# Shared-expert units of all blocks placed among the routing steps; last layer's routing weights spread by DMA

### Which function is being tuned?

```python
# first mixture: 16 experts of width 64, top 2 of 16 within the best 2 of 4 groups, and a shared expert
scores = softmax(xf @ gate_w.T); orig = scores; scores = scores + gate_b
...                                    # keep 2 groups, then top 2 experts
combine = (one_hot(idx, E) * weights[..., None]).sum(1)
h = silu(xf @ We1[e] + be1[e]) * (xf @ We3[e] + be3[e])
y = sum_e combine[:, e] * (h @ We2[e] + be2[e])
z = silu(xf @ ws1 + bs1) * (xf @ ws3 + bs3) @ ws2 + bs2
x = x + tanh(g_ffn[0]) * (y + z)
# second mixture: 8 experts of width 512, top 2
for e in range(8):
    a = gelu(layernorm(xf, ln_w[e], ln_b[e]) @ fc1_w[e] + fc1_b[e])
    out = out + (a @ fc2_w[e] + fc2_b[e]) * comb[:, e:e + 1]
```

### Which lines change?

The shared units of the four blocks come first, with their gatings and low halves on VectorE placed between routing's operations; their sums, scaled and with the bias, are written to SBUF (T2), and VectorE adds each block's expert sum to them. Units follow one list, `UNITS0`, unrolled, with the turning of the routing weights as two entries of it. Top two is found by maxima and comparisons instead of MAX8 and FIND_INDEX8. In the last layer, for blocks 1 to 3, routing weights go to DRAM and back, broadcast to 128 partitions, and the spread products and their copies are left out.

```diff
+        UNITS0 = [("shared", b, 0) for b in range(B)]
+        UNITS0 += [("expert", b, q) for b in range(B) for q in range(E0 // 2)]
+        UNITS0.insert(B + 2, ("combine", 0, 0))
+        UNITS0.insert(B + 13, ("combine", 1, 0))
 # TensorE, first mixture
-            def block0(b, last):
-                for u in range(9):
-                    free = (acc0, b + 1) if u == 0 else (scaled0, 8 * b + u)
-                    if not (last and u > 6):
-                        up_unit0(b, u + 2, free)
...
-                    if u < 8:
...
-                        pe.matmul(bank(7), sel0[:, u, :], combT[:, cols_b], start=True, stop=True).then_inc(cb0, 1)
-                    pe.wait_ge(glu_lo_done, 9 * b + u + 1)
-                    split_product(bank(6), ...).then_inc(down0, 1)
+            def down_unit0(p):
...
+                pe.wait_ge(comb_lo, b + 1)
+                if p == B:
+                    pe.wait_ge(shared_out, B)
+                else:
+                    pe.wait_ge(scaled0, experts(p))
+                pe.matmul(bank(7), sel0[:, q, :], routed, start=True, stop=True).then_inc(cb0, 1)
...
+                pe.wait_ge(glu_lo_done, units(p) + 1)
+                split_product(bank(6), we2_hi[:, q, :], we2_lo[:, q, :], g_hi, g_lo, start=False, stop=(q == E0 // 2 - 1)
+                              ).then_inc(down0, 1)
+            for p in range(len(UNITS0)):
+                if p + 2 < len(UNITS0):
+                    up_unit0(p + 2)
+                if UNITS0[p][0] != "combine":
+                    down_unit0(p)
 # VectorE, first mixture
+            def weighted_unit(p):
+                kind, b, q = UNITS0[p]
+                v.wait_ge(cb0, experts(p) + 1)
+                v.wait_ge(glu0, units(p) + 1)
+                v.tensor_tensor(glu[:, p % 3, :], glu[:, p % 3, :], bank(7), ALU.mult).then_inc(scaled0, 1)
...
             did(v.tensor_tensor(mhi, lo1, lo2, ALU.max))
+            glu_unit(0)
             so_far()
...
+            glu_low(0)
+            glu_unit(1)
...
+            glu_low(3)
...
+            glu_unit(5)
+            comb_lows(6)
+            for p, (kind, b, q) in enumerate(UNITS0):
+                if p < B:
+                    continue
+                if kind == "expert":
+                    weighted_unit(p)
+                if p + 1 > glu_issued and p + 1 < len(UNITS0):
...
+                        glu_unit(p + 1)
...
+                if kind == "expert" and b and q == 0:
+                    block_done(b - 1)
+                if kind == "expert":
+                    glu_low(p)
 # second mixture
+            for b in range(1, B):
+                sp.wait_ge(comb_stored[b], 16)
+                for e in range(E1):
...
+                    sp.dma_start(spread_rows[e], comb_rows[e, N * b:N * b + N].partition_broadcast(P)
+                                 ).then_inc(spread_in[e], 16)
-                    if f == 0 and not (first and e < 2):
+                    if f == 0 and first and e > 1:
...
                         spread(b, e)
```

More of the change, by code:

```diff
@@ L43 @@
 CHOICE = [(34, NR), (22, 34), (11, 22), (0, 11)]
-R_COMB0, R_GAP1, R_L1 = 22, 9, 18
+R_COMB0, R_GAP1, R_L1 = 29, 9, 18
 LO = 32
@@ L155, in r4 @@
             return v
+        R4o[0] = 3 * N
         pr = r4([W, E0])
@@ L161, in build @@
         beat2 = r4([W, 4, 4])
-        top = r4([W, 8])
-        topi = r4([W, 8], U32)
-        topf = r4([W, 8])
         oh1 = r4([W, E0])
@@ L170, in build @@
         iota_e = sb("iota_e", [P, E0])
-        from_last = sb("from_last", [P, E1])
+        from_last = sb("from_last", [P, E0])
         def rounded(name, shape):
@@ L217, in build @@
         cbs = slots(R3, 6 * N, 2)
+        spread_rows = [w[:, :, :].rearrange("p e f -> p (e f)")[:, N * k:N * k + N]
+                       for w in (we1, we3, we2, sel0_words) for k in range(2)]
         gelu_hi = part("gelu_hi", "R4", 0, [P, 4, N])
@@ L323, in build @@
         t_hi = sem("t_hi")
+        shared_out = sem("shared_out")
+        comb_stored = [sem(f"comb_stored{b}") for b in range(B)]
+        spread_in = [sem(f"spread_in{e}") for e in range(E1)]
         stored = sem("stored")
         T_LAT, T_X1, T_E0, T_X2, T_E1, T_OUT = range(6)
+        comb_rows = nc.dram_tensor("comb_rows", (E1, B * N), F32).ap()
         block = ctx.enter_context(nc.Block())
@@ L379, in build, with units, experts, last_of @@
         PT_BANKS = [0, 1, 7]
-        COMB_BANKS = [2, 5, 6, 7]
+        T0_BANKS = [2, 5, 1, 4]
+        UNITS0 = [("shared", b, 0) for b in range(B)]
+        UNITS0 += [("expert", b, q) for b in range(B) for q in range(E0 // 2)]
+        UNITS0.insert(B + 2, ("combine", 0, 0))
+        UNITS0.insert(B + 13, ("combine", 1, 0))
+        def units(p):
+            return sum(k != "combine" for k, _, _ in UNITS0[:p])
+        def experts(p):
+            return sum(k == "expert" for k, _, _ in UNITS0[:p])
+        def last_of(b):
+            return UNITS0.index(("expert", b, E0 // 2 - 1))
         LN_CTX, LN_LAT, LN_E0, LN_DTW, LN_G1 = range(5)
@@ L470, in _ @@
                 sp.dma_start(*skewed(c, True)).then_inc(skew[c], 16)
+            for b in range(1, B):
+                sp.wait_ge(comb_hi, 4 + b + 1)
+                sp.dma_start(comb_rows[:, N * b:N * b + N], combT_words[0:E1, N * b:N * b + N]).then_inc(comb_stored[b], 16)
+            for b in range(1, B):
+                sp.wait_ge(comb_stored[b], 16)
+                for e in range(E1):
+                    if b > 1:
+                        sp.wait_ge(y1_used, 2 + E1 * (b - 1) + e + 1)
+                    sp.dma_start(spread_rows[e], comb_rows[e, N * b:N * b + N].partition_broadcast(P)
+                                 ).then_inc(spread_in[e], 16)
             for g in range(4):
@@ L501, in _ @@
             g.wait_ge(consts, 4)
-            g.tensor_scalar(from_last[:, :], iota_e[:, 0:E1], -1.0, float(E1), ALU.mult, ALU.add).then_inc(consts, 1)
+            g.tensor_scalar(from_last[:, :], iota_e[:, :], -1.0, float(E0), ALU.mult, ALU.add).then_inc(consts, 1)
             for k in range(2):
@@ L656, in _ @@
             v.sem_inc(pv_free, 1)
-            v.sem_inc(glu0, 3)
             v.sem_inc(gelu_lo_done, 4)
@@ L799, in high_halves @@
                     v.tensor_copy(into[:, 4 * g:4 * g + 4, :], full[:, 4 * g:4 * g + 4, :]).then_inc(t_hi, 1)
[L801 to L816, removed]
             def comb_low_group(order, g, k, n):
@@ L822, in comb_low_group, with comb_lows, glu_unit, glu_low @@
                                 ).then_inc(comb_lo, 1)
-            def comb_low(layer, n):
-                for g, k in enumerate(COMB_BANKS):
-                    comb_low_group(4 * layer + g, g, k, n)
+            def comb_lows(p):
+                for h in range(2):
+                    n = 2 * UNITS0[p][1] + h
+                    comb_low_group(n, n, p % 3 + 3 * h, E0)
+            def glu_unit(p):
+                kind, b, q = UNITS0[p]
+                v.wait_ge(silu0, units(p) + 1)
+                v.scalar_tensor_tensor(out=glu[:, p % 3, :], in0=bank(3 + p % 3),
+                                       scalar=col("be3", q) if kind == "expert" else col("bs3"), in1=silu[:, p % 3, :],
+                                       op0=ALU.add, op1=ALU.mult).then_inc(glu0, 1)
+            def weighted_unit(p):
+                v.wait_ge(cb0, experts(p) + 1)
+                v.wait_ge(glu0, units(p) + 1)
+                v.tensor_tensor(glu[:, p % 3, :], glu[:, p % 3, :], bank(7), ALU.mult).then_inc(scaled0, 1)
+            def glu_low(p):
+                v.wait_ge(glu_hi_done, units(p) + 1)
+                v.tensor_tensor(glu_lo[:, p % 3, :], glu[:, p % 3, :], glu_hi[:, p % 3, :].bitcast(F32),
+                                ALU.subtract).then_inc(glu_lo_done, 1)
+            def block_done(b):
+                v.wait_ge(shared_out, b + 1)
+                v.wait_ge(down0, units(last_of(b)) + 1)
+                t4b = T2[:, 4 * b:4 * b + 4, :]
+                v.scalar_tensor_tensor(out=t4b, in0=bank(6).rearrange("p (w n) -> p w n", w=4), scalar=tg[:, 2:3],
+                                       in1=t4b, op0=ALU.mult, op1=ALU.add).then_inc(acc0, 1)
             v.wait_ge(b_slot, B)
@@ L874, in _ @@
             did(v.tensor_reduce(hi1, beat.rearrange("p w g o -> p (w g) o"), AX.X, ALU.add))
+            glu_low(1)
+            glu_unit(2)
             so_far()
@@ L879, in _ @@
             so_far()
-            top_two(scr, E0)
+            same0, rest0 = (x.rearrange("p w g o -> p w (g o)") for x in (beat, beat2))
+            order0 = from_last[:, :].unsqueeze(1).to_broadcast([P, W, E0])
+            did(v.tensor_reduce(small[:, 3, :], scr, AX.X, ALU.max))
+            so_far()
+            did(v.tensor_tensor(same0, scr, per_token(small[:, 3, :], E0), ALU.is_equal))
+            glu_low(2)
+            glu_unit(3)
+            so_far()
+            did(v.tensor_tensor(same0, same0, order0, ALU.mult))
+            so_far()
```

(221 more changed lines are left out.)

### What does the profiler show before the change?

How to read it: one execution, slowest core, us unless ns; L and a number is a source line. 1 busy time by engine, 2 the same in 40 slices (tenths; PEclk the granted TensorE clock), 3 DMA queues, 4 the chain that set the end, 5 groups by cost and what they waited for, 6 DMA issues and landing times.

```text
span 606.2 us, 8823 instructions
## 1 busy us (share of the span) xinstructions
PE 520.3 (86%) x2711; PEld 394.3 (65%) x2711; DVE 450.4 (74%) x1177; ACT 351.8 (58%) x629; POOL 89.3 (15%) x144
## 2 busy tenths in 40 slices
PE   4987899878889999987957605999999999999996
PEld 4646666554876777764653205796778888888884
DVE  3667977951888787787458987577878788787787
ACT  1577554443325555554419300357899999999994
POOL 6067633205270000000000000030000000000000
PEclk8899999987879999998857956978999999999999
DMA  8300000044000000000010000000000000000001
GB/s 250 91 2 2 0 0 0 1 165 112 2 1 1 1 0 1 0 0 1 3 44 1 0 1 2 1 0 2 1 1 0 2 1 1 0 0 0 1 0 69
DMA packets 11295, 11.45 MB, mean 19 GB/s; under 512 B 5323, under 2 KB 8191, under 8 KB 11007
## 3 DMA queue, kind: packets, MB, share of 16 engines
q1 hardware_dynamic: 9807, 8.11, 4.9%
q10 hardware_dynamic: 1456, 2.95, 1.4%
HBM read 9.35 MB, written 1.05 MB: 17 GB/s over the span
## 4 chain that ended last, share of the span: by engine, by line
PE 63%; DVE 24%; ACT 6%; issue 4%; DMA 2%; ACTq 1%; DVEq 0%
PE PS L1614 14%; PE PS L1618 13%; PE PS L1615 13%; PE PS L1653 6%; PE PS L1526 3%; DVE sums L757 2%; DVE R L949 2%; DVE R L1069 2%; PE PS L1577 2%; DVE R L755 2%; PE PS L1536 2%; DVE R L761 1%; DMA cn<-in_ctx 1%; DVE stats L678 1%; PE PS L1845 1%
## 5 line engine op out<-in xcount | busy, mean ns | idle before, releaser
L1123 DVE TENSOR_TENSOR gelu_lo<-R,gelu_hi 128x512 fp32r<-128x512 f32 x128 | 89.4, 700 | 38.0 <-ACT gelu_hi L1480 34.6
L1474 ACT ACTIVATE R<-PS,b1c 128x512 f32<-128x512 f32 x128 | 88.0, 688 | 13.9 <-PE PS L1618 9.2
L1480 ACT ACTIVATE gelu_hi<-R 128x512 fp32r<-128x512 f32 x128 | 80.9, 632 | 4.1
L1526 PE MATMUL PS<-ident 128*128 128x128 f32 x288 | 38.0, 299 | 29.4 <-DVE R L1069 27.9
L1526 PEld LDWEIGHTS PS<-ident 128*128 128x128 f32 x288 | 37.5, 215 | 30.3 <-DVE R L1069 28.5
L1614 PE MATMUL PS<-gelu_hi,fc_lo 128*128 128x512 f32 x128 | 52.2, 408 | 1.0 <-DVE gelu_lo L1123 1.0
L1618 PE MATMUL PS<-x_hi,fc_hi 128*128 128x512 f32 (+1 forms) x128 | 51.6, 403 | 0.2 <-DVE T L1137 0.2
L1614 PE MATMUL PS<-x_hi,fc_lo 128*128 128x512 f32 (+1 forms) x128 | 51.6, 403 | 0.1
L1615 PE MATMUL PS<-x_lo,fc_hi 128*128 128x512 f32 (+1 forms) x128 | 51.2, 400 | 0.0
L1615 PE MATMUL PS<-gelu_lo,fc_hi 128*128 128x512 f32 x128 | 50.7, 396 | 0.0
L1618 PE MATMUL PS<-gelu_hi,fc_hi 128*128 128x512 f32 x128 | 50.5, 394 | 0.0
(11 more groups left out here) (359 smaller groups left out, 1190.8 us busy)
## 6 DMA issues: line engine op xcount, KB each, us to landing
R<-in_L_ffn_fc_w SPq DMA_DIRECT2D x1, 2048.0 KB, 9.2
we<-in_L_ffn_We SPq DMA_DIRECT2D x3, 512.0 KB, 7.5
X<-in_x ACTq DMA_DIRECT2D x1, 1024.0 KB, 5.8
R<-in_L_xattn_Wkv ACTq DMA_DIRECT2D x1, 1024.0 KB, 8.5
out<-X SPq DMA_DIRECT2D x4, 256.0 KB, 2.5
R<-in_L_xattn_Wq SPq DMA_DIRECT2D x1, 512.0 KB, 8.8
wo<-in_L_xattn_Wo ACTq DMA_DIRECT2D x1, 512.0 KB, 7.0
ws<-in_L_ffn_ws SPq DMA_DIRECT2D x3, 64.0 KB, 4.3
```

What stands on the lines that cost most here:

```text
L1123: v.tensor_tensor(gelu_lo[:, u % 4, :], gelu[:, u % 4, :], gelu_hi[:, u % 4, :].bitcast(F32), ALU.subtract).then_inc(gelu_lo_done, 1)
L1474: s.activation(gelu[:, u % 4, :], bank(u % 4), ACT.Gelu_apprx_tanh, bias=b1c[:, u:u + 1]).then_inc(gelu1, 1)
L1480: s.activation(gelu_hi[:, u % 4, :], gelu[:, u % 4, :], ACT.Copy).then_inc(gelu_hi_done, 1)
L1526: pe.matmul(bank(k, P), ident[:, :], ident[:, :], start=True, stop=True)
```

### How fast was the old version?

| | us |
|---|---|
| median of 3 runs (lowest, highest) | 602.96 (602.38, 612.16) |
| profiled execution: time / span | 608.33 / 606.2 |
| PE busy / DVE busy / ACT busy | 520.3 / 450.4 / 351.8 |
| share of the chain that ended last: PE / DVE / ACT | 63% / 24% / 6% |
| VectorE, routing: first operation after the logits, end of the last | 167.87, 181.48 |
| VectorE, routing: from the first MAX8 to the sum of the two choices | 175.71 to 180.60 |
| VectorE, routing: one 128x256 operation, start to start of the next | 0.46 |
| TensorE busy in 210 to 220 us, granted clock | 10.00 of 10.00, 1.00 |

### What was expected?

The prediction took TensorE to set the pace where the change acts. From 603 us it added 65 for the expert stage and 6 for routing and took off 6 for the last layer: 668 us, 80% range 648 to 710.

### Did it help?

New time over old: 1.168, so slower.

| | before | after |
|---|---|---|
| median, us | 603.75 (4 runs) | 706.76 (4 runs) |
| ratio after / before, fast runs, 95% interval (the two medians give 1.171) | | 1.168 (1.162 to 1.174) |
| profiled execution: time / span, us | 608.33 / 606.2 | 706.57 / 704.5 |
| PE busy / DVE busy, us | 520.3 / 450.4 | 554.0 / 434.7 |
| first operation of routing to TensorE's first transposes after the mixture | 167.87 to 274.69 | 167.24 to 380.73 |

The profiled execution before is 4.6 us longer than the median before, so the spans differ by 98.3 us and the medians by 103.0. In the profiles, the stage with routing and the first mixture takes 213.5 us in place of 106.8, so +106.7. The second mixture takes 192.3 in place of 199.9, so -7.5. Everything else makes the remaining -0.9 us.

The account below looks back on a forecast made before the run.

Parts of the forecast that it names:

- The serial chain: First expert stage: without the spread product's one-unit lead, a unit takes 4.8 us; 154 us against 89 before, +65 us.
- The clock: First expert stage: a slowed granted clock as upward risk, 10 to 30 us if it falls in part, outside the sum.
- Routing: Routing: VectorE gets 5 gatings and 4 low halves ahead of the routing result, 9 x 0.7 us, +6 us.
- The last layer: Last layer: 24 spread products of 0.23 us leave a saturated TensorE, -6 us; the copies they fed had been hidden.
- The other outcome: First expert stage: weighting overlaps up products after all; stage -9 us, routing +6, last layer -6, time 594 us.

### Why was the prediction right, and what it undersized?

The kernel went from 603.75 to 706.76 us, nearly all of it in the stage with routing and the first mixture (106.8 to 213.5 us). The main cause is the place of one product. TensorE executes in order, and the change issues the product that spreads a unit's routing weights directly before TensorE waits for what VectorE and ScalarE make of it; before, it was issued one unit earlier. TensorE then stands idle for about 2.2 us in nearly every one of the 32 expert units, and the granted clock falls. With that product alone moved back one unit in the changed kernel, the time was 602.74 us (ratio to the kernel before 0.995, 0.992 to 0.999). With it alone issued late in the old kernel, the time rose from 607 to 727 us.

**The serial chain.** The forecast was 4.8 us a unit in place of 2.5: a start of the chain, the weighting and the two halves, then nine products at the full clock. A unit that ran at the full clock took 4.76 us. This step held. The stage was to grow by 65 us by it and by 6 in routing. With six idle products put into each unit's stall, which hold the clock up, the stage grew by 76 us (106.8 to 183.0), 5 more than the 71, and the whole kernel took 671.7 us, where the sum of all terms gave 668. That run's mean unit was 5.03 us, since units at the edges of blocks took longer, for which the forecast had no term.

**The clock.** This is the term that was mis-sized. The forecast sum had no clock in it, and named 10 to 30 us as a risk. In the changed kernel's trace the granted clock was 0.50 to 0.83 in the stage's 20 us stretches, products started 0.43 us apart (1.2 GHz) in many units and 0.23 (2.4 GHz) in others, and a mean unit took 5.99 us. Six idle products in each stall brought the clock back to 0.91 to 1.00 and saved 35.0 us, 30 of them in the stage. TensorE had been idle about 2.2 us in each unit of 4.8 when the clock fell. The Trainium skill, "TensorE: Matmul & The Clock Gate", section "What's actually happening", says that the throttled state is the default and that activity releases it; the run with idle products agrees. The section "A second HAM failure mode: psum-queue depth-cycling" on the same page describes short idle times between groups of matmuls that make the clock swing between its two levels, which is what the two spacings of 0.23 and 0.43 us in one loop show here.

The range of 648 to 710 us held the time, near its upper end, and the stated value was 39 us low, of which the clock is 30 to 35. The range reached that far only by its allowance for a slower clock, whose size was a guess from slices of the page before and not worked out.

**Routing.** +6 us was forecast for the gatings and low halves put between its operations on VectorE. From the first operation of routing to the turning of its result on TensorE it was 13.7 us before (167.87 to 181.54) and 21.4 after (167.24 to 188.61), +7.7. VectorE had the result at 186.0 (its last operation starts at 185.61 and takes 0.42), 18.8 us after its first operation in place of 13.6: +5.2, so this term held. TensorE came 2.6 us later, since it was still in 48 short filler products on the identity; that was in no term. The trace shows this order; it was not tested by a run.

```profile
183.26 5.52 PE L1593 MATMUL PS<-ident 128*128 128x128 f32 x48
188.61 0.60 PE L1610 MATMUL PS<-ident,R 128*16 128x128 f32 x4
```

**The last layer.** -6 us was forecast for 24 spread products of 0.23 us; measured -7.5 us (199.9 to 192.3), and -6.6 us in the run with the lead put back (403.04 to 596.34). The step held, within what the traces can tell: with the last layer unchanged, the run with the lead taken from the old kernel took 197.2 us for it (523.52 to 720.72), 2.7 less than the kernel before. The DMAs that replace them land in 3.3 us and no wait for them stands in the way.

**The other outcome.** For a chain that overlaps after all, 594 us was forecast, 9 less than the kernel before. The run that restored the overlap took 602.7 us, so the price was 9 us too low; against the kernel before as timed with it (607.4, single runs from 601.6 to 612.4) it is 5 us less. Moving the four shared units out of the loop was to give back 9 us and cost 6, 3 less in all. From the first operation of routing to the transposes after the mixture that run took 110.9 us (165.0 to 275.9), 4 us more than before: routing's result reached TensorE as late as in the changed kernel, and TensorE was busy only 4.5 us of the 8 from 188 to 196 (the first pair of columns behind the length of the stretch is TensorE's busy time and products, the column behind the last bracket its granted clock).

```profile
188.00:192.00 4.00, 2.32 (x8) 1.42 (x9) 2.91 (x5) 0.73 (x2) 0.00 (x0) 1.00 0.00 0
192.00:196.00 4.00, 2.20 (x10) 1.50 (x9) 1.24 (x2) 1.21 (x2) 0.00 (x0) 0.98 0.00 0
```

With the lead kept, the move and the last layer together are thus worth about -0.5%: the last layer gives some 6 us, and the moved shared units lose 4 of them. The kernel before alone varies by more than the difference.

### What carries over to other kernels?

On an engine that executes in order, what counts is how many of its own instructions stand between the one that starts a chain on other engines and the wait for that chain's end. When a loop is rewritten, check for each pair of producer and wait that the distance has stayed; here one small product of 0.23 us, one unit later, cost 103 us. When such a stall opens in a loop that was saturated, add the time of TensorE's products at its lower clock to the forecast, as a term and not as a risk: here it was about a third of the loss. And work moved into a latency-bound phase is free only as far as no engine on that phase's chain has to do it.

### What did the runs show of the hardware that was not expected?

In the changed kernel TensorE was idle about 2.2 us in each unit of 4.8 us, and the granted clock then fell, to 0.50 over the whole of 220 to 240 us; with idle products in the same gaps, so that about 0.8 us of each unit stayed idle, it was 0.91 to 1.00. In the old loop with the lead removed, which has nearly the same gaps (up to 2.3 us), three stretches of 20 us stood at 0.50, and the mean was 0.63 against 0.71. The runs don't say why the same pattern holds one level in one stretch and the other in the next.
